# Six gate products moved from the third thinking step to the first

## The edit

`FIRST` says how many gate products are done when each step's border begins. With the products at the borders taken off, the four steps had 31, 19, 25 and 22 of them behind their pieces; now they have 37, 19, 19 and 22. Since 37 products over 32 pieces put two behind five of the pieces, a half tile can be finished by a count that passes a multiple of 8, and `half_done` is made to see that.

```diff
-        FIRST = [8, 42, 66, 96, 123]
+        FIRST = [8, 48, 72, 96, 123]
         GAPS = [(2, 0, 1)] + [(2, 2, 1)] * (STEPS - 1)
         HID_A, HID_B = 11, 18
...
         def half_done(step, q):
 
             u = gates_after(step, q)
-            return divmod(u // KD - 1, 2) if u % KD == 0 and u != gates_after(step, q - 1) else None
+            return divmod(u // KD - 1, 2) if u // KD > gates_after(step, q - 1) // KD else None
```

## The computation

```python
x_norm = layer_norm(x, in_gamma, in_beta)
thought = x_norm[:, -1, :] @ agg_w + agg_b
for _ in range(4):
    t = layer_norm(thought, pn_gamma, pn_beta)
    t = gelu(t @ d1_w + d1_b)
    thought = thought + (t @ d2_w + d2_b)
broadcast = (thought @ bc_w + bc_b)[:, None, :]
gate = sigmoid(x @ gate_w + gate_b)
out = layer_norm(x + gate * broadcast, out_gamma, out_beta)
```

## The kernel as it stood

| | us |
|---|---|
| median of 3 runs | 678.23 (677.93 to 679.87) |
| profiled execution, time | 676.5 |
| profiled execution, span | 674.7 |
| TensorE busy | 651.7 (97%) |
| VectorE busy | 319.3 (47%) |
| ScalarE busy | 95.2 (14%) |

### One profiled run, no edit

One profiled execution on the slowest core, in us unless ns is written; L12 is line 12 of the kernel. 1 busy time (PEld: TensorE's weight loads), 2 busy tenths in 40 slices (PEclk: granted clock), 3 DMA queues, 4 the chain that ended last, 5 costly groups with the idle time before them and its releaser, 6 DMA issues. The chain is left out here.

```text
span 674.7 us, 12950 instructions
## 1 busy us (share of the span) xinstructions
PE 651.7 (97%) x5696; PEld 342.6 (51%) x5696; DVE 319.3 (47%) x666; ACT 95.2 (14%) x157; POOL 78.4 (12%) x93
## 2 busy tenths in 40 slices
PE   9999999999999999999998989999999999899996
PEld 4488888864545545555455433532433433243442
DVE  2796558742875587555756511020120102010897
ACT  2302011123310000000002130111010201010221
POOL 1020010000012231123213000000000000040222
PEclk9999999999999999999999999999999999999999
DMA  8970000044159231031229999989998998999953
GB/s 332 418 238 1 3 2 1 1 170 175 65 179 430 109 126 63 8 117 63 101 87 383 373 377 423 368 320 408 383 369 331 359 361 323 371 356 381 411 228 126
DMA packets 27416, 157.57 MB, mean 234 GB/s; under 512 B 3584, under 2 KB 4576, under 8 KB 13920
## 3 DMA queue, kind: packets, MB, share of 16 engines
q1 hardware_dynamic: 24192, 147.73, 56.7%
q10 hardware_dynamic: 3168, 9.01, 3.6%
HBM read 144.67 MB, written 12.06 MB: 232 GB/s over the span
## 5 line engine op out<-in xcount | busy, mean ns | idle before, releaser
L1695 PE MATMUL ps<-mem 128*32 128x512 f32 x1024 | 131.2, 594 | 1.7 <-ACT mem L585 1.7
L1581 PE MATMUL ps<-mem 128*128 128x512 f32 x256 | 113.5, 594 | 0.0
L1404 PE MATMUL ps<-mem 128*128 128x256 f32 x448 | 100.2, 382 | 0.0
L585 ACT ACTIVATE mem<-ps 128x512 f32<-128x512 f32 (+1 forms) x83 | 45.6, 560 | 386.0 <-PE ps L1362 248.3
L1404 PEld LDWEIGHTS ps<-mem 128*128 128x128 f32 x448 | 84.2, 190 | 12.3 <-issue 1.0
L1376 PE MATMUL ps<-mem 128*128 128x512 f32 x192 | 86.2, 597 | 0.0
L1242 DVE TENSOR_TENSOR mem<-ps,mem 128x512 f32<-128x512 f32 x16 | 11.1, 691 | 144.3 <-PE ps L1695 144.2
L1581 PEld LDWEIGHTS ps<-mem 128*128 128x128 f32 x256 | 47.2, 190 | 52.4 <-issue 52.1
L1810 PE MATMUL ps<-mem 128*32 128x256 f32 x1024 | 65.6, 381 | 3.9 <-DMA mem<-in_L_ffn_d_w_dram 3.9
L1798 PE MATMUL ps<-mem 128*32 128x512 f32 x512 | 64.1, 594 | 5.4 <-DMA mem<-in_L_ffn_d_w_dram 5.3
L507 POOL TENSOR_TENSOR mem<-mem 128x1 f32<-128x1 f32 (+3 forms) x26 | 18.9, 726 | 396.9 <-DVE mem L1215 194.7
(11 more groups left out here) (163 smaller groups left out, 516.8 us busy)
## 6 DMA issues: line engine op xcount, KB each, us to landing
mem<-in_L_ffn_d_w_dram SPq DMA_DIRECT2D x86, 1024.0 KB, 7.4
mem<-in_x_dram SPq DMA_DIRECT2D x2, 2048.0 KB, 19.0
mem<-in_xT_dram SPq DMA_DIRECT2D x2, 2048.0 KB, 25.8
mem<-in_WqT_dram SPq DMA_DIRECT2D x4, 1024.0 KB, 24.4
mem<-in_WoT_dram SPq DMA_DIRECT2D x1, 4096.0 KB, 12.4
mem<-in_x_dram SPq DMA_DIRECT2D x8, 512.0 KB, 3.4
mem<-in_L_ffn_agg_w_dram SPq DMA_DIRECT2D x4, 1024.0 KB, 6.5
mem<-in_L_ffn_gate_w_dram SPq DMA_DIRECT2D x1, 4096.0 KB, 16.9
```

Of the source, the lines that this page charges most:

```text
L585: return nc.scalar.activation(dst, src, ACT.Copy)
L1404: last = nc.tensor.matmul(to, w[:, k, :], xs[:, k, :], start=k == 0, stop=k == QUAD - 1)
L1581: last = nc.tensor.matmul(bank(2 + n), oT[:, g, k, :], woT[:, k, n * BANK:(n + 1) * BANK], start=(k == 0), stop=(k == KD - 1))
L1695: last = nc.tensor.matmul(bank(4 + n)[r, :], zT[:, k, r], gw[:, k, n * BANK:(n + 1) * BANK], start=(k == 0), stop=(k == KD - 1))
```

## A guess before measuring

The prediction took TensorE to bound the thinking steps, with the weight stream close behind. Its terms, -1.72 + 0.83 + 0.9 = 0.0 us, gave 678.2 us, between 675.8 and 680.4.

## Measured

New time over old: 1.0078, so slower.

The changed kernel takes 684.29 us (median of 6 executions, 681.95 to 685.48) against 679.05 us before on the same occasions: a ratio of 1.0078, 95% interval 1.0054 to 1.0103. It is slower by 5.2 us, or 0.8%.

A forecast was written before the change was run, and what follows sets the result against it.

The forecast's parts named there:

- First step: First thinking step: two moved products fill TensorE's 3.04 us wait for a piece, -1.72 us; the other four only lengthen it.
- Border: End of the first step: product 48 on the last piece exposes a wait for ScalarE's copy, +0.83 us.
- Third step: Third step without 5.16 us of work: limited by the stream by turns, about +0.9 us of new waits there and behind.
- The row that it used: Third step's profile row: 59.83 us x 347 GB/s = 20.8 MB moved; without 5.16 us the step would take 54.7 us.
- The floor of 54.1 us: Third step: its 20.8 MB would take 54.1 us at the first step's 384 GB/s.
- The rival of the forecast: Late first-step products let the stream get ahead; second step's DMA waits go, none new in third: about 675.8 us; faster: 0.2.

## Looking back

### Why the prediction was wrong

**Outcome and cause.** The change was forecast to leave the time at 678.2 us (675.8 to 680.4); it made the kernel 0.62 to 0.78% slower in two measurements, 682.5 and 684.3 us. The main cause: the six products lengthen the first step, where little waits, and taking them out of the third step gains almost nothing, because there the weight stream (18 pieces of 1 MB in each step, through a ring of three slots) and not TensorE sets the step's length. Each half was run alone. Six extra products in the first step: +3.7 us (ratio 1.0054, 1.0027 to 1.0081). Six products left out of the third step, all else in place: -1.0 us (ratio 0.9985, 0.9958 to 1.0012). With the 0.83 us of a new wait at the end of the first step that is 3.5 us, inside the 2.6 to 5.8 us of one measurement of the changed kernel and just under the 3.7 to 7.0 of the other.

**First step: right.** Two of the moved products were to fill 1.72 us of TensorE's 3.04 us wait for a piece, the other four to lengthen the step, 3.4 us in all. The wait fell to 1.37 us in the first trace after the change and to 0.2 to 1.2 us in the other five with the new table. With the extra products alone the traced first step grew by 3.5 us and the kernel by 3.7.

**Border: right, but not whole.** Product 48, the last of a token tile, now falls on the last piece of the first step, and the product behind the next tile's transposes was to wait 0.83 us there for ScalarE's copy. Every trace with the new table has 0.83 us there. What the forecast left out is that the transposes themselves, 1.0 us of TensorE, moved with it from the second step into the first. The second step did not get shorter for it.

**Third step: the term that failed.** The forecast took it that the third step without 5.16 us of work would become limited by the stream only by turns, for 0.9 us of new waits there and behind it. Left out altogether, the 5.16 us returned 1.0 us, so the term is 4.2 us (2.3 to 6.0 by the interval). With 4.2 in its place the forecast's own sum gives -1.72 + 0.83 + 4.2 = 3.3 us, 681.5 us. Three things were wrong in it:

- The row that it used stops 1.15 us short of the end of the step. The whole step took 60.98 us and moved 60.98 us x 346 GB/s = 21.1 MB, so without the six products it had 55.8 us left and not 54.7.
- The floor of 54.1 us came from the first step's 384 GB/s. The first step also loads resident pieces, and no other step reached that rate: the second, third and fourth ran at 346 to 377 GB/s in the traces before and after. At 366 GB/s, the highest rate of any third step traced (the one with six products left out), 21.1 MB take an estimated 57.7 us. The step itself took 58.9 us there, and 58.5 and 60.2 us in two traces of the changed kernel. Part of the lost rate is seen where the third step begins: for 6.5 us, while the layer norm of the thought is made, TensorE uses no piece (505.4 to 511.9), the three slots fill up, and the queue's next load waits 7.1 us for a slot. The kernel after, around the first piece of its third step, and what the load queue waited for from 511 to 532 us (in total, times, longest):

```profile
509.00:512.00 3.00, 2.81 (x30) 0.81 (x26) 1.43 (x5) 0.38 (x1) 0.71 (x1) 1.00 0.71 298
512.00:514.00 2.00, 2.00 (x24) 0.58 (x20) 0.00 (x0) 0.00 (x0) 0.00 (x0) 1.00 0.03 12
514.00:516.00 2.00, 2.00 (x24) 0.65 (x20) 0.00 (x0) 0.00 (x0) 0.00 (x0) 1.00 1.04 295
516.00:518.00 2.00, 2.00 (x24) 0.58 (x20) 0.00 (x0) 0.00 (x0) 0.00 (x0) 1.00 0.98 414
SPq L434 <- PE ps L1798: 19.4, 6, 7.1
```

  The DMA share falls to 0.03, with TensorE at work, and 414 GB/s come back once slots are free. The Trainium skill, page "DMA: Bandwidth & Descriptors", section "Where 436 GB/s comes from", works out 435.2 GB/s as the ceiling of the ports between the DMA engines and SBUF. The busiest slices of 2 us agree roughly (414 here, and 442, a little above it, in one of the kernel before), while the steps' means stay far below. A rate reached while loads are always waiting gives no floor for a step whose buffers forbid loads for part of the time. That a deeper ring would raise the rate was not tried.
- The second step, with the same number of products in 55.39 us, was taken as proof that such a step costs about 55 us. That was one trace: it took 54.3 to 57.7 us in others with whole pieces. And the third step has a wait of 0.83 us for ScalarE's copy on top.

Three more experiments agree that the stream limits the third step. With half of each streamed piece loaded, the step fell by 4.42 us when the products left it (59.24 to 54.82), against 0.75 and 2.5 us in two traces with whole pieces. Three extra products, 2.6 us of TensorE, put into the changed kernel's third step in the place of a wait of 2.76 us vanished there: the step took 59.9 us, between the 58.5 and 60.2 us without them. And with a finished tile's load and store moved back to where they were before the change, that one wait of 2.76 us turned into seven of 3.4 us together, with a step of 58.9 us. So the time is not lost to where that traffic stands.

**The rival of the forecast fell.** It had the stream getting ahead through the longer first step, for 675.8 us. The ring holds three pieces, so the stream can be ahead by no more than these. With six extra products in the first step and nothing else changed, TensorE's waits for pieces in the second step were 3.2 us against 1.5 before.

**The clock is not the cause.** The first trace after shows the clock at half for 3.4 us; a second trace of the same kernel, of an execution of 682.2 us, has the full clock in all steps. In that measurement the mean granted clock was 0.997 over 11 executions of the changed kernel and 0.996 over 24 of the kernel before, and the kernel was slower all the same. In the first measurement the mean was 0.994 over six, so an estimated 1 us of its 5.2 may be the clock's.

**Open.** The halves and the copy's wait give 3.5 us (4.3 by the medians), the kernel lost 4.2 (3.3 by the medians) and 5.2. The 1.0 us of transposes that moved into the first step is in neither half and may be the rest, but no run has it alone, and the intervals are wider than the gap. The second step took 56.3 to 57.3 us in the four traces of the changed order in which it was left alone, against 55.4 before and 54.3 with the third step lighter, though it holds no more products and 1.0 us less of transposes. The traffic of a finished tile, which moved within that step, need not be the reason: with only the first step made heavier, and that traffic in its old place, the second step took 57.7 us. Two attempts to move the traffic back decide nothing, since the late store held up the next step's start itself (a wait of 2.8 us in one, 0.4 us in the other), and the spread between executions is of the same size. It remains unsettled.

### What to carry to other kernels

Work taken out of a stage pays only down to the time in which its data arrives. Read the rate for that over a whole turn of the stage itself, with the stretches in which the ring is full and nothing may load, and not from a neighbour where other loads run as well. The third step here, with its DMA engines busy for 0.92 of it and 1.1 us of waits for pieces, looked bound by TensorE and had little to give: of 5.16 us taken out it returned about a fifth, while the same work added to the first step cost 3.7 us. Before moving work between stages, price the two halves apart.

### What the runs showed of the hardware

The granted clock fell from 2.4 to 1.2 GHz for about 3.4 us behind some waits of TensorE and not behind others, longer ones among them. It fell after 1.97 and 1.84 us in the run with the lighter third step, after 2.76 us in the changed kernel, and after 2.24 to 2.97 us in the two runs with the second step's traffic moved back. It did not fall after 3.04 us before the change, after 2.74 and 2.17 us in the second trace of the changed kernel, or after 2.33 us in the run with three extra products. The first of these:

```profile
404.69 1.65 PE L1799 MATMUL ps<-mem 128*32 128x512 f32 x8 [1.97 <-DMA mem<-in_L_ffn_d_w_dram]
406.09 1.96 PE L1696 MATMUL ps<-mem 128*32 128x512 f32 x8
407.80 1.37 PE L1799 MATMUL ps<-mem 128*32 128x512 f32 x8
408.99 1.04 PE L1696 MATMUL ps<-mem 128*32 128x512 f32 x8
```

Much of the spread between executions comes with the stream: the 23 executions of the kernel before with whole pieces lie within 7.3 us, and the four with half of each piece loaded within 0.7 us. Four are few, and the changed kernel with half pieces still spread over 4.4 us, by one execution of four.
